# A neighbour-max and expert kernel: two more gathers for the last row tile, two slots of 384 columns, ranks from half marks

### Which function is being tuned?

```python
# x (8, 1024, 128) f32, adj (8, 1024, 1024) i32 of 0 and 1
mask = A != 0
vals, idx = top_k(where(mask, -arange(N), -inf), 25)   # the first 25 neighbours of each row
feats = where(valid[..., None], X[idx], -inf)           # X = layernorm(x)
agg = feats.max(axis=2)
agg = where(degree <= 25, maximum(agg, 0.0), agg)
x = x + relu(concatenate([X, agg]) @ W + b)
x = x + ffn(layernorm(x))                               # 16 experts, two per row
```

### Which lines change?

Row tile 3 of each chunk fetches ten neighbours instead of eight: two more indirect DMAs, one more search, one more maximum. The two first slots then leave out that tile's 128 columns. The 0/1 marks become 0 and 0.5 with a zero ahead of each row, and the running sum adds the mark before and the mark itself: it is n - 0.5 at the n-th neighbour and a whole number elsewhere, so the rank products go. From the second chunk on, the second input of the running sum is a copy of the marks that ScalarE puts into PSUM. Running sums move from slots 0, 2, 5, 10 to slots 2, 4, 7, 11.

```diff
+    XG = 2
+    XT = CT - 1
+    SHORT = CH - P
-    COUNT_AT, FIND_AT, ROWS_AT = (0, 2, 5, 10), (1, 3, 7, 11), 12
+    COUNT_AT, FIND_AT, ROWS_AT = (0, 2, 5, 9), (2, 4, 7, 11), 12
...
+        def columns(s):
+            return SHORT if s < XG else CH
+        def blocks_of(v, s):
+            return v.rearrange("p (j c) -> p j c", c=CH)[:, :, 0:columns(s)]
...
             def gather(k, h, i):
...
+                for c in range(drawn(i) - SG):      # drawn(i): 10 for tile 3, else 8
+                    pool.indirect_dma_start(
+                        out=near_x[:, c, :], out_offset=None, in_=feat[:, :],
+                        in_offset=bass.IndirectOffsetOnAxis(ap=nb_row[:, h, CT, c:c + 1].bitcast(u32), axis=0))\
                         .then_inc(s_near[i], 16)
...
-                    act.activation(onehot[:, ring(h, s), part], rank_t[h][:, part], ACT.Abs,
-                                   bias=slot_bias[:, s:s + 1]).then_inc(s_dist, 1)
+                    act.activation(blocks_of(onehot[:, ring(h, s), part], s), blocks_of(rank_t[h][:, part], s), ACT.Abs,
+                                   bias=slot_bias[:, s:s + 1], scale=2.0).then_inc(s_dist, 1)
...
+            def copy_marks(k, i):
+                act.wait_ge(s_member, CT * k + i + 1)
+                act.wait_ge(s_running, CT * k + i)
+                act.activation(marks_ps[:, :], marks[:, i % 2, 2:N + 2], ACT.Copy).then_inc(s_copied, 1)
...
+                    if prep and s in COUNT_AT:
+                        copy_marks(k + 1, COUNT_AT.index(s))
...
-                dve.tensor_scalar(member[:, i, :], adj_in[:, i, :], 0.0, None, ALU.not_equal).then_inc(s_member, 1)
+                dve.tensor_scalar(marks[:, i % 2, 2:N + 2], adj_in[:, i, :], 0.0, 0.5, ALU.not_equal, ALU.mult).then_inc(s_member, 1)
...
-                dve.tensor_tensor_scan(running[:, i, :], member[:, i, :], nought.broadcast_to([P, N]), 0.0, ALU.add, ALU.max)\
+                dve.tensor_tensor_scan(running[:, i, :], marks[:, i % 2, 1:N + 1],
+                                       marks[:, i % 2, 2:N + 2] if first else marks_ps[:, :], 0.0, ALU.add, ALU.add)\
                     .then_inc(s_running, 1)
-            def rank_members(k, i):
-                dve.wait_ge(s_running, CT * k + i + 1)
-                dve.tensor_tensor(member[:, i, :], member[:, i, :], running[:, i, :], ALU.mult).then_inc(s_ranked, 1)
...
-                last = dve.max_index(found[:, i, :], wanted[:, :], member[:, i, :])
-                if i == CT - 1:
+                last = dve.max_index(found[:, i, :], wanted[:, :], running[:, i, :])
+                if i == XT:
+                    last = dve.max_index(found[:, CT, :], wanted_x[:, :], running[:, i, :])
                     last.then_inc(s_top, 1)
...
+                if i == XT:
+                    dve.tensor_tensor(halves[:, 0:XG, :], halves[:, 0:XG, :], near_x[:, :, :], ALU.max).then_inc(s_half, 1)
...
-                dve.tensor_tensor(agg[:, h, :], bank[ring(h, s)][:, :], agg[:, h, :], ALU.max).then_inc(s_max, 1)
+                have = SHORT if s <= XG else CH
+                if s == XG:
+                    dve.tensor_copy(agg[:, h, SHORT:CH], bank[ring(h, s)][:, SHORT:CH])
+                dve.tensor_tensor(agg[:, h, 0:have], bank[ring(h, s)][:, 0:have], agg[:, h, 0:have], ALU.max).then_inc(s_max, 1)
...
                     if prep and s in COUNT_AT:
                         make_member(k + 1, COUNT_AT.index(s))
-                        count_members(k + 1, COUNT_AT.index(s))
                     if prep and s in FIND_AT:
-                        rank_members(k + 1, FIND_AT.index(s))
+                        count_members(k + 1, FIND_AT.index(s))
                         find_members(k + 1, FIND_AT.index(s))
...
-                        last = pe.matmul(bank[r][:, :], xparts[:, h, j, part_, :], onehot[:, r, j * CH:(j + 1) * CH],
+                        last = pe.matmul(bank[r][:, 0:columns(s)], xparts[:, h, j, part_, :], onehot[:, r, j * CH:j * CH + columns(s)],
```

More of the change, by code:

```diff
@@ L57, in build @@
     assert SCALE * np.sqrt(C - 1) < 65504 and HALVES == 2 and SG == 8
-    assert len(ACT_SLOTS) * 2 < S and CT == 4 and ACT_SLOTS[0] < AHEAD < ACT_SLOTS[1]
+    assert XG <= SG // 4 and XG < S and len(ACT_SLOTS) * 2 < S and CT == 4 and ACT_SLOTS[0] < AHEAD < ACT_SLOTS[1]
     BIG = 3.0e38
@@ L99, in build @@
         shared = sb("shared", [P, 4, NB * CH], f16)
-        member = shared[:, 0, :].rearrange("p (t n) -> p t n", t=CT)
-        running = shared[:, 1, :].rearrange("p (t n) -> p t n", t=CT)
-        rank_t = (shared[:, 2, :], sb("rank_t", [P, NB * CH], f16)[:, :])
+        running = shared[:, 0, :].rearrange("p (t n) -> p t n", t=CT)
+        rank_t = (shared[:, 1, :], sb("rank_t", [P, NB * CH], f16)[:, :])
+        marks = shared[:, 2:4, :].rearrange("p r f -> p (r f)")[:, 0:2 * (N + 2)].rearrange("p (r n) -> p r n", r=2)
         wanted = sb("wanted", [P, SG], f16)
-        found = sb("found", [P, CT, SG], u32)
-        valid = sb("valid", [P, CT, SG], f32)
+        wanted_x = sb("wanted_x", [P, SG], f16)
+        found = sb("found", [P, CT + 1, SG], u32)
+        valid = sb("valid", [P, CT + 1, SG], f32)
         floor = sb("floor", [P, 2, CT], f32)
-        nb_row = sb("nb_row", [P, 2, CT, SG], i32)
+        nb_row = sb("nb_row", [P, 2, CT + 1, SG], i32)
         feat_end = sb("feat_end", [P, 1], f32)
         near = sb("near", [P, CT, SG, C], f32)
+        near_x = sb("near_x", [P, XG, C], f32)
         halves = sb("halves", [P, SG // 2, C], f32)
@@ L214, in build @@
         bank = [ctx.enter_context(nc.psum_tensor(f"slot{i}", [P, CH], f32)) for i in range(NRING)]
-        rk_ps = [ctx.enter_context(nc.psum_tensor(f"rk_ps{i}", [P, CH], f32)) for i in range(2)]
+        marks_ps = ctx.enter_context(nc.psum_tensor("marks_ps", [P, N], f32))
+        rk_ps = [marks_ps[:, i * CH:(i + 1) * CH] for i in range(2)]
         fin_ps = ctx.enter_context(nc.psum_tensor("fin_ps", [P, CH], f32))
         y_ps = rk_ps
-        nought = rk_ps[0][:, 0:1]
         s_w = sem("weights_loaded")
@@ L228, in build @@
         s_member = sem("member_done")
+        s_copied = sem("marks_copied")
         s_running = sem("running_count_done")
-        s_ranked = sem("ranks_done")
-        s_nought = sem("nought_ready")
+        s_wanted = sem("wanted_ranks_ready")
         s_top = sem("top_chain")
@@ L330, in gathered, with drawn @@
         def gathered(b, h):
-            return SG * (2 * b + h + 1)
+            return 2 * b + h + 1
+        def drawn(i):
+            return SG + XG if i == XT else SG
+        def columns(s):
+            return SHORT if s < XG else CH
+        def blocks_of(v, s):
+            return v.rearrange("p (j c) -> p j c", c=CH)[:, :, 0:columns(s)]
         QUADS = TILES // QT
@@ L340, in build @@
         TURN_AT, LOGITP_AT, LOGITD_AT, PICK_AT, RANKP_AT, RANKD_AT, SEND_AT, MAP_AT = 6, 7, 8, (9, 10), 12, 12, 12, 14
-        N_CONST = 17
+        N_CONST = 18
         LAST = (B - 1) * NB
@@ L385, in turn @@
             def turn(k, h, i):
-                sp.wait_ge(s_ranked, CT * k + i + 1)
+                sp.wait_ge(s_running, CT * k + i + 1)
                 sp.nop(nofuse=True)
@@ L393, in turn @@
                     sp.nop(nofuse=True)
-                sp.dma_start_transpose(rank_t[h].rearrange("p (j c) -> p j c", j=NB)[:, :, i * P:(i + 1) * P], member[:, i, :])\
+                sp.dma_start_transpose(rank_t[h].rearrange("p (j c) -> p j c", j=NB)[:, :, i * P:(i + 1) * P], running[:, i, :])\
                     .then_inc(s_turned[i], 16)
@@ L438, in _ @@
             sp.wait_ge(s_top, NCHUNK)
+            sp.wait_ge(s_running, CT * NCHUNK)
             for i in range(CT):
@@ L527, in _ @@
                                         pattern=[[1, P]], channel_multiplier=-1))
-            iota(slot_bias[:, :], [[-1, S]], -(SG + 1), 0)
+            iota(slot_bias[:, :], [[-2, S]], -(2 * SG + 1), 0)
             iota(wanted[:, :], [[1, SG]], 1, 0)
+            iota(wanted_x[:, :], [[1, SG]], SG + 1, 0)
             done(pool.memset(one[:, :], 1.0))
@@ L552, in gather @@
                         in_offset=bass.IndirectOffsetOnAxis(ap=nb_row[:, h, i, c:c + 1].bitcast(u32), axis=0))\
+                        .then_inc(s_near[i], 16)
+                for c in range(drawn(i) - SG):
+                    pool.indirect_dma_start(
+                        out=near_x[:, c, :], out_offset=None, in_=feat[:, :],
+                        in_offset=bass.IndirectOffsetOnAxis(ap=nb_row[:, h, CT, c:c + 1].bitcast(u32), axis=0))\
                         .then_inc(s_near[i], 16)
@@ L614, in distances @@
                     part = slice(p * HALF_ROW, (p + 1) * HALF_ROW)
-                    act.activation(onehot[:, ring(h, s), part], rank_t[h][:, part], ACT.Abs,
-                                   bias=slot_bias[:, s:s + 1]).then_inc(s_dist, 1)
+                    act.activation(blocks_of(onehot[:, ring(h, s), part], s), blocks_of(rank_t[h][:, part], s), ACT.Abs,
```

(58 more changed lines are left out.)

### What did one profiled run look like?

How to read it: one execution, slowest core, us unless ns; L and a number is a source line. 1 busy time by engine, 2 the same in 40 slices (tenths; PEclk the granted TensorE clock), 3 DMA queues, 4 the chain that set the end, 5 groups by cost and what they waited for, 6 DMA issues and landing times.

```text
span 1298.0 us, 24404 instructions
## 1 busy us (share of the span) xinstructions
PE 1231.3 (95%) x6928; PEld 707.6 (55%) x6928; DVE 1087.8 (84%) x2096; ACT 956.3 (74%) x1028; POOL 907.5 (70%) x806
## 2 busy tenths in 40 slices
PE   1999999999999999999999999999999985999994
PEld 0444454445444544445444544444445475999994
DVE  7989897989798989898989898989888764556876
ACT  2796978798869886987799688968896652555553
POOL 1678566776777677757775778677758654777665
PEclk9999999999999999999999999999999998999998
DMA  8634333433333424433433343334243495336754
GB/s 232 143 83 130 83 100 77 129 104 94 91 110 105 117 72 116 117 97 79 131 102 91 96 124 91 91 96 123 59 112 121 120 168 114 92 98 175 205 167 147
DMA packets 181187, 149.35 MB, mean 115 GB/s; under 512 B 85218, under 2 KB 159332, under 8 KB 181092
## 3 DMA queue, kind: packets, MB, share of 16 engines
q1 hardware_dynamic: 146752, 92.16, 28.8%
q0 software_dynamic: 25088, 51.50, 14.0%
q10 hardware_dynamic: 9252, 4.67, 1.3%
HBM read 97.80 MB, written 33.67 MB: 101 GB/s over the span
## 4 chain that ended last, share of the span: by engine, by line
PE 57%; DVE 16%; issue 13%; ACT 4%; SPq 3%; POOL 3%; DMA 2%; DVEq 1%; POOLq 0%; ACTq 0%
PE slot L1286 40%; PE slot L1385 9%; DVE onehot L874 5%; PE rk_ps L1394 4%; DVE agg L884 2%; ACT onehot L623 2%; POOL dispatched L561 2%; DVE shared L776 1%; SPq L464 1%; ACT xs L637 1%; POOL near L550 1%; PE slot L1369 1%; DVE shared L788 1%; DMA xin<-in_x 1%; DVE stats L838 1%
## 5 line engine op out<-in xcount | busy, mean ns | idle before, releaser
L1286 PE MATMUL slot<-onehot,xparts 128*128 128x512 f16 x4352 | 956.2, 380 | 29.9 <-DVE onehot L874 27.8
L550 POOL DMA_INDIRECT near<-feat,nb_row x512 | 595.9, 1164 | 260.5 <-issue 154.9
L1286 PEld LDWEIGHTS slot<-onehot,xparts 128*128 128x128 f16 x4352 | 424.8, 98 | 528.8 <-issue 37.2
L623 ACT ACTIVATE onehot<-onehot,one 128x2048 f16<-128x2048 f16 x190 | 368.8, 1989 | 0.0
L615 ACT ACTIVATE onehot<-rank_t,slot_bias 128x2048 f16<-128x2048 f16 x96 | 186.7, 1992 | 94.7 <-PE slot L1286 94.7
L884 DVE TENSOR_TENSOR agg<-slot,agg 128x512 f32<-128x512 f32 x256 | 174.6, 682 | 61.1 <-PE slot L1286 57.0
L615 ACT ACTIVATE onehot<-shared,slot_bias 128x2048 f16<-128x2048 f16 x94 | 182.7, 1991 | 49.7 <-PE slot L1286 41.1
L599 POOL DMA_INDIRECT pair_rows<-onehot x144 | 154.2, 1071 | 58.1 <-issue 49.8
L561 POOL DMA_INDIRECT dispatched<-pay,pos_i x128 | 152.5, 1191 | 59.6 <-issue 38.1
L1385 PE MATMUL slot<-onehot,xs 128*128 128x128 f32 x1152 | 156.0, 279 | 6.8 <-DVE xs L1098 5.1
L783 DVE TENSOR_TENSOR_SCAN shared<-shared,rk_ps 128x1024 f16<-128x1024 f16 x64 | 146.3, 2286 | 2.2
(11 more groups left out here) (151 smaller groups left out, 791.5 us busy)
## 6 DMA issues: line engine op xcount, KB each, us to landing
adj_in<-in_adj SPq DMA_DIRECT2D x64, 512.0 KB, 4.3
onehot<-dispatched SPq DMA_DIRECT2D x144, 64.5 KB, 1.9
near<-feat,nb_row POOLq DMA_INDIRECT x512, 2.5
near<-pair_rows SPq DMA_DIRECT2D x14, 512.0 KB, 5.0
dispatched<-fill SPq DMA_DIRECT2D x16, 322.5 KB, 9.2
xin<-in_x SPq DMA_DIRECT2D x8, 512.0 KB
feat<-xs SPq DMA_DIRECT2D x8, 512.0 KB, 4.2
shared<-in_L_ffn_w SPq DMA_DIRECT2D x2, 2048.0 KB, 12.8
```

What stands on the lines that cost most here:

```text
L550: pool.indirect_dma_start(out=near[:, i, c, :], out_offset=None, in_=feat[:, :], in_offset=bass.IndirectOffsetOnAxis(ap=nb_row[:, h, i, c: ...
L623: last = act.activation(part, part, ACT.Relu, bias=one[:, 0:1], scale=-1.0)
L1286: last = pe.matmul(bank[r][:, :], xparts[:, h, j, part_, :], onehot[:, r, j * CH:(j + 1) * CH], start=(j == 0 and part_ == 0), stop=(j == ...
```

### What were the times without the change?

| what | value |
|---|---|
| time, median of 3 | 1302.95 us (1302.51 to 1303.99) |
| the profiled execution: time, span | 1299.75 us, 1298.0 us |
| busy: TensorE, VectorE, ScalarE, GpSimd | 95%, 84%, 74%, 70% of the span |
| mean granted clock of TensorE | 0.991 |
| running sum (L783), one | 2286 ns |
| search for 8 ranks in 1024 (L793), one | 1219 ns |
| gather (L550), 512 of them, one | 1164 ns |
| one pass of ScalarE over half a one-hot (L615, L623) | 1990 ns |

### What was expected?

The loop through GpSimd, not TensorE alone, was to limit the gain: 2.7 us at the start, 1.7 in the first chunk, three pairs at 1.2, less about 2.5 in the last chunk, some 5.5 us faster: 1297.5 us, range 1290 to 1304.

### What happened to the run time?

Slower: a run takes 0.54% more time than it did.

The changed kernel took 1311.49 us (1309.11 to 1312.02, four runs) against 1303.47 us of the kernel before in the same comparison: a ratio of 1.0054 (95% interval 1.0043 to 1.0066), slower by 7 us by the ratio and by 8 us by the medians. It was forecast to be about 5.5 us faster, and the measured time lies above the range.

A forecast was written before the change was run, and what follows sets the result against it.

The forecast's parts named there:

- the loop through GpSimd: In each pair of chunks, GpSimd's gathers and scatters, not TensorE alone, limit the gain to about 1.2 us instead of 3.4.
- eight chunks and three pairs: Counts used: 13.8 us saved over eight chunks if TensorE alone set the time; three pairs at 1.2 us in the sum.
- The price of the loop: Between second chunk and next chunk's first slot: added gathers and later neighbour rows use up 4.4 us of room.
- 4.4 us of room: At a pair's end: VectorE's low part done at 527.5, while TensorE's slot 16 ended near 532.0.
- 2.8 us of gathers: On GpSimd, two more gathers a chunk add about 2.8 us, more where VectorE collides.
- rows that come 2.5 us later: The last running sum moves beside slot 11's searches, so neighbour rows come about 2.5 us later against the slots.
- a gain of 1.2 us a pair: Per pair of chunks, the loop through GpSimd gives about 1.2 us instead of 3.4; three pairs are counted.
- the 1.7 us by which two slots get shorter: On TensorE, two slots of 384 columns instead of 512 save 1.73 us a chunk.
- ScalarE's copies: Some 4 us a chunk on ScalarE, partly repaid by its short one-hot, fitting its idle time.
- The strongest way to the other side: Late gathers stall VectorE in second chunks, one-hots come late, each pair loses 2 us: about 1307 us; slower overall 0.17.
- The start: Before the first chunk: 2.7 us saved, as four rank products leave the only chain there.
- The end: In the last chunk: later rows and late gathers cost about 2.5 us.

### Why was the prediction wrong?

The main cause of the slower time is the order of VectorE's work at the end of each batch's second chunk. The two extra gathers come last among that chunk's gathers on GpSimd; VectorE waits up to 5.6 us for them in order to reduce them, and only behind that does it make the low f16 part of X for the next batch, for which TensorE then waits 1.5 to 2.7 us in six of the seven passages from batch to batch. With the reduction moved one slot later, behind the low part and the maximum of slot 15, in second chunks only and with nothing left out, the kernel took 0.991 of the time before instead of 1.0054, and that wait of TensorE was gone. The wait ate up the gain, and the low clock behind it made a loss of it: a pair of chunks (one batch) took 126.9 us before, 127.0 us where the clock stayed up behind the wait, and 128.8 us where it fell.

- *What bounds the kernel.* The prediction said that the loop through GpSimd, and not TensorE alone, would set the gain. That was right. With the extra gathers left out a pair of chunks took 124.2 us, with them 127.9 us (126.9 us before).
- *How many chunks.* The prediction counted eight chunks and three pairs. There are eight batches of two chunks: 16 chunks, and seven passages from one batch to the next. This alone makes every term that is paid by the pair more than twice as large, to either side.
- *The price of the loop, the step that failed.* The loop runs from the rows of neighbours of a second chunk over its gathers, the last reduction and the low part to the next batch's first slot, and from there to the next rows. The prediction saw 4.4 us of room in it, against 2.8 us of gathers and rows that come 2.5 us later, and said that this uses up the room; yet it put a gain of 1.2 us a pair in the sum, with no working for it. By its own terms 0.9 us are lacking, and a gain is left, of 0.8 us, only if the 1.7 us by which two slots get shorter also shorten the loop. They do not. Measured in one pair whose clock stayed up: from the rows of neighbours to the last gather 72.0 us (69.5 before), so the gathers cost 2.5 us, about as forecast. From the last gather to the first slot 5.9 us, where the low part was ready after 5.5 us before. From the first slot to the next rows 49.3 us (47.4 before). With half marks, copies and later running sums alone, and every slot full, this leg took 49.1 us: they make the rows 1.7 us later, and two slots that are 1.7 us shorter in sum gave nothing of it back. In that stretch the chain of the changed kernel no longer runs through TensorE but through VectorE's running sums and one-hots and ScalarE's copies between them. The room, 4.3 us to the start of the first slot, minus 2.5, 0.5 and 1.9 is a loss of 0.6 us where 1.2 us of gain were forecast.
- *The clock, not foreseen.* In three of six pairs TensorE came out of its wait at the low clock (a mean of 0.79 over 8 us), and the first short slot took 4.3 to 4.5 us instead of 2.8. Of the 6.0 us that the six pairs cost together, 5.2 us came with it. In the kernels without that wait no first slot was slow.
- *The strongest way to the other side* was named nearly as it came: late gathers hold up VectorE in each second chunk. What came late, though, was the low part and not the one-hots. It was put at 2 us a pair and thought unlikely; it was 1.0 us a pair, over more than twice as many.
- *The start.* Forecast 2.7 us less, as four rank products go from the first chain; the first rows of neighbours came at 34.4 us instead of 35.4, and those of the second batch's second chunk at 196.5 us instead of 198.6.
- *The end.* Forecast 2.5 us more in the last chunk; from its rows of neighbours to the end of its last slot it took 2.5 us more, as forecast. The start, six pairs and the last chunk sum to -2.1 + 6.0 + 2.5 = 6.4 us, near the 7 to 8 us measured. The 5.1 us by which the profiled expert stage was longer stand beside this sum, unexplained; the kernel before itself took 1303.5 us in this comparison and 1298.3 and 1298.9 us in the later ones, so as much can come from elsewhere than the change.
- *ScalarE's copies* were said to fit its idle time. Taking them away made the kernel slower, 1.043 of the time before, since the running sum then reads SBUF twice and gathers wait for it: the gather beside it took 2.73 us instead of 0.94. They cost less than they save.
- *The short slots* do pay once the wait is gone: 126.0 us a pair with half marks and full slots, 124.55 us with short slots, all gathers and the later reduction. That is 1.5 us of the 3.5 us a pair that TensorE saves; VectorE and ScalarE together hold 39% of that kernel's chain and TensorE 32%.

### What carries over to other kernels?

When an engine that is not the bottleneck is given more work, follow the loop: who waits for its last piece, and what stands behind that wait in the waiter's order though it doesn't need it. Add the loop up leg by leg from the trace and compare it with the period; a loop with 4 us of room does not take 5 us of new work, however idle the engine looks, and a saving that lies beside the loop does not make room in it. Then move what the others need ahead of the wait: here one number did it, and turned 1.0054 into 0.9909. Count the repeats from the loop's bounds before multiplying.

### What did the runs show of the hardware?

- VectorE's running sum with both inputs in SBUF holds up GpSimd's indirect DMAs: the gather beside it took 2.73 us instead of 0.94 and ended 0.7 us behind the sum. With one input in PSUM the sum took as long (2277 against 2287 ns on average), and the longest gather of the whole run was 1.96 us. Between 100 and 1000 us the gathers and scatters that began in the first 1.2 us of a running sum took 2.30 us on average without the copies and 0.95 us with them. The Trainium skill, page "SBUF — State Buffer", section "Who interferes with whom", says that a VectorE instruction with two SBUF inputs contends with a GpSimd instruction that reads SBUF; the trace agrees for a gather, whose row numbers lie in SBUF: 2.73 against 0.94 us.
- TensorE's granted clock fell behind short waits: over 402 to 410 us its mean was 0.79, after a wait of 2.71 us. After a wait of 2.69 us, in another pair, it stayed at 1.00. With the extra gathers in second chunks only it fell after a wait of 2.09 us (0.79 over 272 to 280 us) and stayed at 1.00 after 1.87 us (400 to 408 us); after a wait of 2.05 us the slot took 2.77 us, as at the full clock. The length of the wait alone did not decide it.
